# One kernel change: rf rows broadcast by DMA instead of spread by TensorE, and the exponent spread in two 64-row halves

## The chip, the cores and the metric

The kernel runs on one core of a Trainium2 chip. The metric is the device time of one execution in microseconds (us); lower is better. The kernel before takes 4600.35 us, the median of 3 runs (4597.83 to 4600.59).

## What is computed

64 graphs of 128 nodes with 128 features pass through four graph layers (a GCN, a GRU run over the nodes, a second GCN and a SchNet-like layer), each followed by a residual sum and a layer norm, all in fp32. The change touches the last layer. For each graph, with A = E = adj:

```
g[i,j,:] = exp(coeff * (E[i,j] - offsets)^2)          # 64 offsets
h[i,j,:] = ssp(g[i,j,:] @ W1.T + b1)                  # 128 features; ssp(x) = softplus(x) - ln 2
rf[j,:]  = r[j,:] @ Wa.T
y[i,f]   = sum_j rf[j,f] * (h[i,j,:] @ W2.T + b2)[f] * A[i,j]^2
out      = ssp(y @ Wd1.T + bd1) @ Wd2.T + bd2
```

## The kernel before, in words

The program is a row of blocks, one stage after the other. What comes ahead of the last layer (loads, first GCN, projections and GRU, second GCN) is touched only in the loads: there the weights of the exponent's product are built (wk, L183 to L208), transposed by TensorE (L180) and copied as bf16 into half (L218). In the GRU stage GpSimd cuts each graph's exponent into 8 bf16 parts (L585 to L609), which go to DRAM (e_parts).

**Preparing stage (L756 to L882).** It handles two graphs at a time, 32 pairs, double buffered. VectorE normalises x (x3), GpSimd squares adj (a2, L804) and writes x back (L805), TensorE transposes x3 (L820) and multiplies by Wa (ps_f, L837). ScalarE copies the product as fp32 (rfs, L856) and as bf16 (cut part 0, L857); VectorE and GpSimd make two more bf16 parts of the rest (L874, L881, L809). SyncE stores a2 (L783) and, three pairs late, the three parts of rf (L788). rfs cannot be written again until the parts' DMAs have landed (act.wait_ge(rf_out...), L855). At its head GpSimd fills rows 0 to 31 of e_ring with ones (L796).

**Main stage (L885 to L1092).** A step is one group of 8 rows j of one graph against all 128 nodes i, so 16 groups a graph (GPB) and 1024 steps in all; adj is symmetric, so the roles of i and j can be exchanged. Every engine walks the steps in order (all_groups), each with a lag that its step function fixes (FIRST 1, RF 2, SOFT 2, H 3, OUT 4). For group k:

- TensorE, spread (L981): one bf16 product of 18 rows of e_ring by half gives the exponent of 64 offsets for two halves of the group, 512 columns in PSUM (ps_e). rf_spread (L989): two 3-row bf16 products with ones (partitions 32 to 34 and 64 to 66) lay 8 rows of rf on all partitions of PSUM (ps_rf, 1024 columns).
- ScalarE: gauss = exp(ps_e) (L1051), ex = exp(ps_v + b1) (L1045), ex = ln(0.5 ex + 0.5) (L1054).
- TensorE, first (L971): two fp32 products of 64 rows by 512 columns give ps_v (L977).
- VectorE, in this order in its step: h = max(ps_v + b, ex) of group k-3 (L1075), the cap min(ex, 2^60) of group k-2 (L1080), once a graph the sum of ps_y into y (evacuate, L1066), then ws = ps_rf * W2 of group k-3 (L1087).
- GpSimd: ha = h * a2 of group k-3 (L1034). It waits for h_ok, for the a2 rows and for the cap of group k-2.
- TensorE, outer (L998): 8 fp32 products of 128 by 128 by 128 of ws and ha, summed in ps_y (L1006).

All DMAs are issued by SyncE. load_a2 (L942) lays 8 rows of a2 on all partitions, 512 KB a group, into one of 4 slots, once ha of four groups ago is done. load_e (L926) brings the exponent parts and the rf parts of 8 groups in 10 DMAs. The order is the program's: within a graph, groups 0 to 15, with load_e before groups 4 and 12 (L951).

The step of GpSimd and the order of VectorE's last three instructions matter to what follows:

```
pool.wait_ge(h_ok, k + 1)
if live(SOFT):
    pool.wait_ge(cap_ok, k + 2)
nc.gpsimd.tensor_tensor(ha[:, u, :], h[:, u, :], a2[:, u, :], ALU.mult).then_inc(ha_ok, 1)
...
nc.vector.tensor_scalar_min(ex[:, v, :], ex[:, v, :], EXP_CAP).then_inc(cap_ok, 1)
...
nc.vector.tensor_tensor(ws[:, w, :]..., ps_rf[:, :]..., w2_rows, ALU.mult).then_inc(ws_ok, 1)
```

Of the kernel before, what the change touches and what calls it, by code (L numbers as in the profile page):

```python
# [63 lines left out]
def build(nc, B, x, adj, adjt, weights, w1t, columns, rows, halves, out, parts):  # L64
# [6 lines left out]
    rf_parts = parts.rearrange("t b j f -> (t b) j f").rearrange("(b t) j f -> b t j f", t=3)  # L71

    ctx = ExitStack()
    with ctx:
# [678 lines left out]
        e_ring = big[:, 0:HG * 512].bitcast(BF16).rearrange("p (s c) -> p s c", s=2)  # L753
        y_all = big[:, B * P:2 * B * P]

        with ExitStack() as cx, nc.Block() as block:  # L756
# [20 lines left out]
            def _(sp):  # L777
                def body(g, u, live):
                    b = 2 * g if isinstance(g, int) else sp.snap(2 * g)
                    b3 = 2 * g - 6 if isinstance(g, int) else sp.snap(2 * g - 6)  # L780
# [450 lines left out]
```

## Time and profile before

| what | value |
|---|---|
| median of 3 runs | 4600.35 us |
| the profiled execution | 4597.55 us |
| its span in the profile | 4595.8 us |
| TensorE busy | 4192.4 us, 91% |
| VectorE busy | 3735.2 us, 81% |
| ScalarE busy | 3051.9 us, 66% |
| GpSimd busy | 2934.7 us, 64% |
| DMA queue of SyncE | 599.88 MB, 39.1% of 16 engines |

The span runs from the first to the last instruction of the profile; the execution's own time is 1.75 us longer. Busy shares are means over stages of different kinds. The main stage takes about three quarters of the span, and the rows further down are mostly from it. Engines: PE is TensorE (PEld its weight loads), DVE VectorE, ACT ScalarE, POOL GpSimd, SP SyncE; "SPq" marks a DMA's issue. L12 is line 12 of the kernel.

### The profile page before, as it was taken

How to read it: one execution, taken by the hardware profiler on the slowest of the kernel's cores; microseconds unless marked ns; L12 is line 12 of the kernel's file. 1: busy time of each engine (PE TensorE's matmuls, PEld its weight loads, DVE VectorE, ACT ScalarE, POOL GpSimd, SP SyncE). 2: the span in 40 equal slices, each digit the busy share in tenths (PEclk: the TensorE clock that was granted, in tenths of full speed). 3: DMA queues.
4: the chain of work that ended last, by engine and by line, in shares of the span. 5: the costliest groups of instructions: out<-in, count | busy, mean ns of one | idle time of the engine just before them, and what ended most of it. 6: DMA issues, size and time to landing. Idle time of an engine off the chain costs nothing. (4 is left out here: it accounts for less than half of the span.)

```text
span 4595.8 us, 92445 instructions
## 1 busy us (share of the span) xinstructions
PE 4192.4 (91%) x27042; PEld 2923.4 (64%) x27042; DVE 3735.2 (81%) x4932; ACT 3051.9 (66%) x4202; POOL 2934.7 (64%) x2245
## 2 busy tenths in 40 slices
PE   7877775469999999999999999999999999999994
PEld 6767664336666666666666666666666666666662
DVE  5345557249999999999999999999999999999986
ACT  3333343137777777777777777777777777777771
POOL 2278864236666676667666766676666666766670
PEclk9965557569999999999999999999999999999997
DMA  3011110134444444444444444444444444444441
GB/s 87 0 30 41 41 34 13 50 100 160 161 161 161 159 161 161 158 162 161 161 160 160 162 161 159 161 162 161 159 160 160 163 159 160 162 162 159 160 146 37
DMA packets 287427, 601.84 MB, mean 131 GB/s; under 512 B 112928, under 2 KB 151968, under 8 KB 287264
## 3 DMA queue, kind: packets, MB, share of 16 engines
q1 hardware_dynamic: 286800, 599.88, 39.1%
q10 hardware_dynamic: 592, 1.58, 0.1%
q8 instruction: 12, 0.20, 0.0%
q14 instruction: 23, 0.19, 0.0%
HBM read 569.91 MB, written 31.46 MB: 131 GB/s over the span
## 5 line engine op out<-in xcount | busy, mean ns | idle before, releaser
L1034 POOL TENSOR_TENSOR big<-big,adj_t 128x1024 f32<-128x1024 f32 x1024 | 2425.4, 2369 | 1078.8 <-DVE big L1080 1078.8
L1006 PE MATMUL l_ps_y<-big,adj_t 128*128 128x128 f32 x16384 | 2101.4, 281 | 0.0
L1006 PEld LDWEIGHTS l_ps_y<-big,adj_t 128*128 128x128 f32 x16384 | 1906.7, 192 | 231.8 <-issue 231.8
L1045 ACT ACTIVATE big<-l_ps_v,col 128x1024 f32<-128x1024 f32 x1024 | 1141.4, 1115 | 461.3 <-PE l_ps_v L977 461.3
L1075 DVE SCALAR_TENSOR_TENSOR big<-l_ps_v,b_ln,big 128x1024 f32<-128x1024 f32 x1024 | 1313.7, 1283 | 26.0 <-ACT big L1054 1.1
L1054 ACT ACTIVATE big<-big 128x1024 f32<-128x1024 f32 x1024 | 1082.4, 1057 | 305.6 <-DVE big L1080 305.6
L1087 DVE TENSOR_TENSOR adj_t<-l_ps_rf,wt 128x1024 f32<-128x1024 f32 x1024 | 1246.2, 1217 | 0.0
L977 PE MATMUL l_ps_v<-big,w 64*128 64x512 f32 x4096 | 1159.9, 643 | 4.2 <-ACT big L1051 4.2
L1080 DVE TENSOR_SCALAR big<-big 128x1024 f32<-128x1024 f32 x1024 | 709.8, 693 | 255.5 <-ACT big L1045 249.4
L1051 ACT ACTIVATE big<-l_ps_e 128x512 f32<-128x512 f32 x1024 | 604.0, 590 | 5.5 <-PE l_ps_e L986 5.5
L986 PEld LDWEIGHTS l_ps_e<-big,half 18*128 18x128 bf16 x1024 | 92.5, 90 | 789.1 <-issue 778.6
L994 PE MATMUL l_ps_rf<-big,ones_bf 3*128 3x512 bf16 x2048 | 397.7, 385 | 17.2 <-DVE adj_t L1087 17.2
L986 PE MATMUL l_ps_e<-big,half 18*128 18x512 bf16 x1024 | 394.7, 385 | 10.2 <-DMA big<-adj_parts_dram 10.2
L977 PEld LDWEIGHTS l_ps_v<-big,w 64*128 64x128 f32 x4096 | 309.0, 185 | 129.1 <-ACT big L1051 6.2
L551 PE MATMUL gru_ps_r<-gru_h,wt 128*128 128x64 f32 x256 | 88.0, 447 | 95.1 <-DVE gru_h L510 95.1
L498 DVE SCALAR_TENSOR_TENSOR gru_t<-gru_ps_m,col,gru_r 128x64 f32<-128x64 f32 x128 | 36.4, 284 | 163.7 <-ACT big L519 81.9
L523 ACT ACTIVATE gru_r<-gru_ps_r 128x64 f32<-128x64 f32 x128 | 28.7, 224 | 207.6 <-PE gru_ps_r L551 207.6
L551 PEld LDWEIGHTS gru_ps_r<-gru_h,wt 128*128 128x128 f32 x256 | 64.0, 311 | 118.9 <-DVE gru_h L510 118.9
L829 PE MATMUL l3p_ps_q<-l3p_a,l3p_rfs 128*128 128x128 f32 x128 | 38.5, 456 | 102.8 <-ACT l3p_rfs L856 102.8
L874 DVE TENSOR_TENSOR l3p_rest<-l3p_rfs,l3p_cut 128x256 f32<-128x256 f32 x32 | 13.6, 426 | 137.8 <-ACT l3p_cut L857 136.3
L856 ACT COPY l3p_rfs<-l3p_ps_f 128x256 f32<-128x256 f32 x32 | 11.9, 373 | 166.9 <-DMA adj_parts_dram<-l3p_cut 163.1
L403 DVE TENSOR_TENSOR l_proj<-l_ps_p,row 128x384 f32<-128x384 f32 x64 | 35.7, 558 | 103.9 <-PE l_ps_p L416 102.4
(146 smaller groups left out, 2923.0 us busy)
## 6 DMA issues: line engine op xcount, KB each, us to landing
adj_t<-a_rows_dram SPq DMA_DIRECT2D x1024, 512.0 KB, 3.6
e_parts_dram<-gru_cut SPq DMA_DIRECT2D x64, 256.0 KB, 2.6
big<-e_parts_dram SPq DMA_DIRECT2D x1024, 16.0 KB
adj_parts_dram<-l3p_cut SPq DMA_DIRECT2D x96, 64.0 KB, 1.6
big<-adj_parts_dram SPq DMA_DIRECT2D x256, 24.0 KB
a_rows_dram<-l3p_a SPq DMA_DIRECT2D x32, 128.0 KB, 1.8
out_dram<-x_all SPq DMA_DIRECT2D x16, 256.0 KB, 2.3
wt<-in_weights_dram ACTq DMA_DIRECT2D x1, 1088.0 KB, 5.2
```

Source lines behind the costliest of these rows:

```text
L551: nc.tensor.matmul(ps_r[:, u, 0:B], wt[:, WHR, :], before, start=False, stop=True).then_inc(r_mm, 1)
L977: last = nc.tensor.matmul(ps_v[:, u, side * 512:(side + 1) * 512], w1[half_p, :], gauss[half_p, u, :], start=True, stop=True)
L986: nc.tensor.matmul(ps_e[:, :], half[:, :], e_ring[0:E_ROWS, s // HG, s % HG * 512:(s % HG + 1) * 512], start=True, stop=True).then_inc(e_m ...
L994: last = nc.tensor.matmul(ps_rf[:, hf * 512:(hf + 1) * 512], ones_bf[p3, :], e_ring[p3, s // HG, s % HG * 512:(s % HG + 1) * 512], start=T ...
L1006: last = nc.tensor.matmul(ps_y[:, 0:P], ws[:, u, c], ha[:, u, c], start=s == 0 and j == 0, stop=s == GPB - 1 and j == ROWS - 1)
L1034: nc.gpsimd.tensor_tensor(ha[:, u, :], h[:, u, :], a2[:, u, :], ALU.mult).then_inc(ha_ok, 1)
L1045: nc.scalar.activation(ex[:, u, :], ps_v[:, u, :], ACT.Exp, bias=col[:, C_B1:C_B1 + 1]).then_inc(ev_ok, 1)
L1051: nc.scalar.activation(gauss[:, v, :], ps_e[:, :], ACT.Exp).then_inc(g_ok, 1)
L1054: nc.scalar.activation(ex[:, u, :], ex[:, u, :], ACT.Ln, scale=0.5, bias=0.5).then_inc(ln_ok, 1)
L1075: nc.vector.scalar_tensor_tensor(h[:, w, :], ps_v[:, u, :], b1_ln2[:, 0:1], ex[:, u, :], ALU.add, ALU.max).then_inc(h_ok, 1)
L1080: nc.vector.tensor_scalar_min(ex[:, v, :], ex[:, v, :], EXP_CAP).then_inc(cap_ok, 1)
L1087: nc.vector.tensor_tensor(ws[:, w, :].rearrange("p (j f) -> p j f", f=P), ps_rf[:, :].rearrange("p (j f) -> p j f", f=P), w2_rows, ALU.mul ...
```

## The change

1. rf is no longer cut in three parts. The preparing stage stores the fp32 rows rfs (rf_rows), one pair late, in one DMA a pair. The cut, its buffers and its waits are gone.
2. In the main stage load_rows issues two DMAs a group, 512 KB each: 8 rows of rf laid on all partitions (once ws of four groups ago is done), then the a2 rows as before. rf_spread and ps_rf are gone; ws (L1087) is now the product of rf in SBUF and W2 in SBUF, and VectorE waits for the rf DMA of its slot.
3. The exponent parts lie in two halves: rows q*64 to q*64+17 of e_ring hold half of a group's columns each. load_e issues 16 DMAs of half size for 8 groups instead of 8 + 2. spread is two 64-row bf16 products of 256 columns instead of one 18-row product of 512. half and wk have all 128 columns; the ones are laid in all 128 rows of e_ring, which is half as long.
4. gauss and ex are buffers of their own, ws lies in big, rf where ws was.

```diff
-    rf_parts = parts.rearrange("t b j f -> (t b) j f").rearrange("(b t) j f -> b t j f", t=3)
+    rf_rows = nc.dram_tensor("rf_rows_dram", (B, P, P), F32).ap()
...
-        half = sb("half", [E_ROWS, P], BF16)
-        ones_bf = sb("ones_bf", [P, P], BF16)
+        half = sb("half", [P, P], BF16)
...
-            wk = cx.enter_context(nc.sbuf_tensor("ld_wk", [P, E_ROWS // 2, 2], F32))
+            wk = cx.enter_context(nc.sbuf_tensor("ld_wk", [P, P // 2, 2], F32))
...
-                nc.tensor.matmul(ps_wk[0:E_ROWS, 0:P], wk[:, :, :].rearrange("p a h -> p (a h)"), ident,
+                nc.tensor.matmul(ps_wk[:, 0:P], wk[:, :, :].rearrange("p a h -> p (a h)"), ident,
...
+                    for a in (0, 4, 5):
+                        nc.vector.tensor_copy(wk[g, a, side:side + 1], kc[g, 1:2])
...
+                nc.vector.tensor_tensor(wk[:, ONES_ROW // 2, 1:2], kc[:, 3:4], kc_hi[:, :], ALU.subtract).then_inc(wk_step, 1)
+                dve.wait_ge(wk_step, 6)
+                nc.vector.tensor_copy(wk[:, NG // 2:NG // 2 + E_ROWS // 2, :], wk[:, 0:E_ROWS // 2, :]).then_inc(wk_ok, 1)
...
-                nc.vector.tensor_copy(half[:, :], ps_wk[0:E_ROWS, 0:P])
+                nc.vector.tensor_copy(half[:, :], ps_wk[:, 0:P])
...
-        e_ring = big[:, 0:HG * 512].bitcast(BF16).rearrange("p (s c) -> p s c", s=2)
+        e_ring = big[:, 0:HG * 256].bitcast(BF16).rearrange("p (s c) -> p s c", s=2)
...
                     if live(0):
                         sp.wait_ge(sq_ok, g + 1)
                         sp.dma_start(graphs2(a2_rows, b), apart(a2[:, u, :])).then_inc(a2_out[u], 16)
-                    if live(3):
-                        j, v = g - 3, 1 - u
-                        sp.wait_ge(lo_ok, j + 1)
-                        for part in range(3):
-                            sp.dma_start(graphs2(rf_parts[:, part], b3), apart(cut[:, v, part, :])).then_inc(rf_out[v], 16)
-                run_steps(sp, PAIRS, 3, body)
+                    if live(1):
+                        j, v = g - 1, 1 - u
+                        sp.wait_ge(rfs_ok, j + 1)
+                        sp.dma_start(graphs2(rf_rows, b1), apart(rfs[:, v, :])).then_inc(rf_out[v], 16)
+                run_steps(sp, PAIRS, 1, body)
                 for u in range(2):
                     sp.wait_ge(a2_out[u], 16 * ((PAIRS + 1 - u) // 2))
-                    sp.wait_ge(rf_out[u], 48 * ((PAIRS + 1 - u) // 2))
+                    sp.wait_ge(rf_out[u], 16 * ((PAIRS + 1 - u) // 2))
...
-                nc.gpsimd.memset(e_ring[0:32, :, :], 1.0)
+                nc.gpsimd.memset(e_ring, 1.0)
...
-                    if live(3):
-                        j, v = g - 3, 1 - u
-                        pool.wait_ge(mid_ok, j + 1)
-                        nc.gpsimd.tensor_tensor(cut[:, v, 2, :], rest[:, v, :], cut[:, v, 1, :], ALU.subtract).then_inc(lo_ok, 1)
-                run_steps(pool, PAIRS, 3, body)
+                run_steps(pool, PAIRS, 0, body)
...
-                            pe.wait_ge(hi_ok, j - 1)
+                            pe.wait_ge(rfs_ok, j - 1)
...
                             act.wait_ge(q_ok, j - 1)
-                            act.wait_ge(rest_ok, j - 1)
-                            act.wait_ge(rf_out[v], j * 24 - v * 24)
+                            act.wait_ge(rf_out[v], j * 8 - v * 8)
                         nc.scalar.copy(rfs[:, v, :], ps_f[:, v, 0:2 * P]).then_inc(rfs_ok, 1)
-                        nc.scalar.copy(cut[:, v, 0, :], ps_f[:, v, 0:2 * P]).then_inc(hi_ok, 1)
                 run_steps(act, PAIRS, 1, body)
...
-                    if live(2):
-                        j = g - 2
-                        dve.wait_ge(rfs_ok, j + 1)
-                        dve.wait_ge(hi_ok, j + 1)
-                        if is_later(j, 2):
-                            dve.wait_ge(lo_ok, j - 1)
-                        nc.vector.tensor_tensor(rest[:, u, :], rfs[:, u, :], cut[:, u, 0, :], ALU.subtract).then_inc(rest_ok, 1)
                     if live(3):
                         i = g - 3
                         dve.wait_ge(q_ok, i + 1)
                         nc.vector.tensor_scalar(duo(y_all, i), ps_q[:, 1 - u, 0:2 * P], col[:, C_B2:C_B2 + 1], None, ALU.mult).then_inc(y_ok, 1)
-                    if live(2):
-                        dve.wait_ge(rest_ok, j + 1)
-                        nc.vector.tensor_copy(cut[:, u, 1, :], rest[:, u, :]).then_inc(mid_ok, 1)
                 run_steps(dve, PAIRS, 3, body)
...
-        FIRST, RF, SOFT, H, OUT = 1, 2, 2, 3, 4
...
-            gauss = big[:, 4096:5120].rearrange("p (u c) -> p u c", u=2)
-            ex = big[:, 5120:7168].rearrange("p (u c) -> p u c", u=2)
+            gauss = cx.enter_context(nc.sbuf_tensor("l3_gauss", [P, 2, 512], F32))
+            ex = cx.enter_context(nc.sbuf_tensor("l3_ex", [P, 2, 1024], F32))
+            a2, rf = (adj_t[:, n * 4096:(n + 1) * 4096].rearrange("p (u c) -> p u c", u=SLOTS) for n in range(2))
             h, ha = (big[:, 2 * B * P + n * 4096:2 * B * P + (n + 1) * 4096].rearrange("p (u c) -> p u c", u=SLOTS) for n in range(2))
-            a2, ws = (adj_t[:, n * 4096:(n + 1) * 4096].rearrange("p (u c) -> p u c", u=SLOTS) for n in range(2))
-            ps_e = cx.enter_context(nc.psum_tensor("l3_ps_e", [P, 512], F32))
+            ws = big[:, HG * 256:HG * 256 + 4096].rearrange("p (u c) -> p u c", u=SLOTS)
+            ps_e = cx.enter_context(nc.psum_tensor("l3_ps_e", [P, 2, 512], F32))
             ps_v = cx.enter_context(nc.psum_tensor("l3_ps_v", [P, 2, 1024], F32))
-            ps_rf = cx.enter_context(nc.psum_tensor("l3_ps_rf", [P, 1024], F32))
...
-            E_DMAS = E_PARTS + 2
+            rf_in = [cx.enter_context(nc.semaphore(f"l3_rf_in{u}")) for u in range(SLOTS)]
+            E_DMAS = 2 * E_PARTS
...
+                    src = parts_of(e_parts, b)[:, rows].rearrange("t (s h q r) i -> t q h s (r i)", h=2, q=2, r=HALF // 2)
                     for part, row0 in enumerate(E_ROW):
-                        sp.dma_start(e_ring[row0:row0 + 2, side, :].rearrange("h (s c) -> h s c", c=512),
-                                     src[part, rows].rearrange("(s h r) i -> h s (r i)", h=2, r=HALF)).then_inc(e_in[side], 16)
-                    src = parts_of(rf_parts, b)[:, rows].rearrange("t (s h r) f -> h t s (r f)", h=2, r=HALF)
-                    for hf in range(2):
-                        row0 = 32 + 32 * hf
-                        sp.dma_start(e_ring[row0:row0 + 3, side, :].rearrange("t (s c) -> t s c", c=512),
-                                     src[hf]).then_inc(e_in[side], 16)
...
+                    k, u = b * GPB + s, s % SLOTS
+                    rows = slice(s * ROWS, (s + 1) * ROWS)
+                    if is_later(k, SLOTS):
+                        sp.wait_ge(ws_ok, k - SLOTS + 1)
+                    sp.dma_start(rf[:, u, :].rearrange("p (j f) -> p j f", f=P),
+                                 graph(rf_rows, b)[rows].partition_broadcast(P)).then_inc(rf_in[u], 16)
                     if is_later(k, SLOTS):
                         sp.wait_ge(ha_ok, k - SLOTS + 1)
-                    src = graph(a2_rows, b)[s * ROWS:(s + 1) * ROWS]
-                    sp.dma_start(a2[:, s % SLOTS, :].rearrange("p (j i) -> p j i", i=P),
-                                 src.partition_broadcast(P)).then_inc(a2_in[s % SLOTS], 16)
+                    sp.dma_start(a2[:, u, :].rearrange("p (j i) -> p j i", i=P),
+                                 graph(a2_rows, b)[rows].partition_broadcast(P)).then_inc(a2_in[u], 16)
...
-                        load_a2(b, s)
+                        load_rows(b, s)
...
-                    nc.tensor.matmul(ps_e[:, :], half[:, :], e_ring[0:E_ROWS, s // HG, s % HG * 512:(s % HG + 1) * 512],
-                                     start=True, stop=True).then_inc(e_mm, 1)
-
-                def rf_spread(s, k):
-                    if is_later(k, 1):
-                        pe.wait_ge(ws_ok, k)
-                    for hf in range(2):
-                        p3 = slice(32 + 32 * hf, 35 + 32 * hf)
-                        last = nc.tensor.matmul(ps_rf[:, hf * 512:(hf + 1) * 512], ones_bf[p3, :],
-                                                e_ring[p3, s // HG, s % HG * 512:(s % HG + 1) * 512], start=True, stop=True)
-                    last.then_inc(rf_mm, 1)
+                    for q in range(2):
+                        p64 = slice(q * NG, (q + 1) * NG)
+                        last = nc.tensor.matmul(ps_e[:, q, 0:256], half[p64, :], e_ring[p64, s // HG, s % HG * 256:(s % HG + 1) * 256],
+                                                start=True, stop=True)
+                    last.then_inc(e_mm, 1)
...
-                    if live(RF):
-                        c, r, k = back(b, s, RF)
-                        rf_spread(r, k)
...
-                        nc.scalar.activation(gauss[:, v, :], ps_e[:, :], ACT.Exp).then_inc(g_ok, 1)
+                        nc.scalar.activation(gauss[:, v, :].rearrange("p (q c) -> p q c", q=2), ps_e[:, :, 0:256], ACT.Exp).then_inc(g_ok, 1)
...
-                        dve.wait_ge(rf_mm, k + 1)
+                        dve.wait_ge(rf_in[w], c * (16 * (GPB // SLOTS)) + 16 * (r // SLOTS + 1))
                         if is_later(k, SLOTS):
                             dve.wait_ge(y_mm, k - SLOTS + 1)
                         nc.vector.tensor_tensor(ws[:, w, :].rearrange("p (j f) -> p j f", f=P),
-                                                ps_rf[:, :].rearrange("p (j f) -> p j f", f=P), w2_rows, ALU.mult).then_inc(ws_ok, 1)
+                                                rf[:, w, :].rearrange("p (j f) -> p j f", f=P), w2_rows, ALU.mult).then_inc(ws_ok, 1)
```

## Rows read from the trace of the kernel before

**Rows 1.** The trace by windows: busy us (instructions) of each engine, clock, DMA share, GB/s

```profile
1003.00:4477.00 3474.00, 3456.83 (x23468) 2310.59 (x23467) 3173.72 (x3124) 2712.26 (x3059) 2416.62 (x1021) 1.00 0.47 160
290.00:500.00 210.00, 160.21 (x670) 147.63 (x670) 112.88 (x402) 67.93 (x335) 186.78 (x502) 0.50 0.17 42
```

**Rows 2.** The timeline of one main-stage step: start us, us, engine, line, operation [idle before <-releaser]

```profile
2803.99 1.13 PE L977 MATMUL l_ps_v<-big,w 64*128 64x512 f32 x4
2804.77 1.28 DVE L1075 SCALAR_TENSOR_TENSOR big<-l_ps_v,b_ln,big 128x1024 f32<-128x1024 f32 x1
...
2805.05 0.39 PE L986 MATMUL l_ps_e<-big,half 18*128 18x512 bf16 x1
2805.06 0.39 PE L994 MATMUL l_ps_rf<-big,ones_bf 3*128 3x512 bf16 x2
2805.17 1.11 ACT L1045 ACTIVATE big<-l_ps_v,col 128x1024 f32<-128x1024 f32 x1 [0.43 <-PE l_ps_v L977]
...
2805.37 2.05 PE L1006 MATMUL l_ps_y<-big,adj_t 128*128 128x128 f32 x16
2806.18 0.59 ACT L1051 ACTIVATE big<-l_ps_e 128x512 f32<-128x512 f32 x1
...
2806.32 0.69 DVE L1080 TENSOR_SCALAR big<-big 128x1024 f32<-128x1024 f32 x1 [0.26 <-ACT big L1045]
2806.92 1.22 DVE L1087 TENSOR_TENSOR adj_t<-l_ps_rf,wt 128x1024 f32<-128x1024 f32 x1
2807.04 1.06 ACT L1054 ACTIVATE big<-big 128x1024 f32<-128x1024 f32 x1 [0.27 <-DVE big L1080]
2807.09 2.37 POOL L1034 TENSOR_TENSOR big<-big,adj_t 128x1024 f32<-128x1024 f32 x1 [0.99 <-DVE big L1080]
```

**Rows 3.** The cap's line L1080 over the run: ns min/median/max, first and last start

```profile
L1080 DVE TENSOR_SCALAR big<-big x1024: 679/694/696, 989.4 to 4474.1; 128x1024 f32<-128x1024 f32 x171
```

**Rows 4.** Timeline of the GRU stage, VectorE and GpSimd alone; last, the line L504

```profile
481.66 0.43 POOL L595 TENSOR_TENSOR gru_e_re<-gru_e_u,gru_cut 128x128 f32<-128x128 f32 x1
481.72 0.45 DVE L504 TENSOR_TENSOR gru_omz<-gru_ones_b,gru_z 128x64 f32<-128x64 f32 x1
...
484.77 0.21 DVE L504 TENSOR_TENSOR gru_omz<-gru_ones_b,gru_z 128x64 f32<-128x64 f32 x1
...
L504 DVE TENSOR_TENSOR gru_omz<-gru_ones_b,gru_z x128: 210/332/460, 262.1 to 660.5; 128x64 f32<-128x64 f32 x128
```

**Rows 5.** Timeline of the second GCN's end, and of the preparing stage's head

```profile
759.04 0.40 POOL L673 COPY x_all<-l_x 128x256 f32 x1
...
761.09 0.70 POOL L673 COPY x_all<-l_x 128x256 f32 x1
761.12 0.41 DVE L746 TENSOR_TENSOR x_all<-l_t,x_all 128x256 f32<-128x256 f32 x1
...
768.70 6.92 POOL L796 MEMSET big<- 32x8192 bf16 x1 [6.91 <-POOLq L224]
768.74 7.02 DVE L258 TENSOR_SCALAR l3p_x<-x_all,mean,rstd 128x128 f32<-128x128 f32 x2 [0.31 <-PEq L224]
```

**Rows 6.** DMA view of 2800 to 3000 us: packets, MB, share; KB each, us to landing

```profile
q1 hardware_dynamic: 9896, 32.24, 46.6%
...
adj_t<-a_rows_dram SPq DMA_DIRECT2D x59, 512.0 KB, 3.6
```

**Rows 7.** Preparing stage: L856 over the run, its waits in total, its first two instructions

```profile
L856 ACT COPY l3p_rfs<-l3p_ps_f x32: 372/373/373, 778.2 to 973.0; 128x256 f32<-128x256 f32 x32
...
ACT l3p_rfs L856 <- DMA adj_parts_dram<-l3p_cut: 163.1, 29, 5.7
...
778.23 0.37 ACT L856 COPY l3p_rfs<-l3p_ps_f 128x256 f32<-128x256 f32 x1 [0.51 <-PE l3p_ps_f L837]
...
780.63 0.37 ACT L856 COPY l3p_rfs<-l3p_ps_f 128x256 f32<-128x256 f32 x1 [1.48 <-PE l3p_ps_f L837]
```

**Rows 8.** SyncE's queue at the head of the main stage: issues of exponent parts

```profile
978.71 2.46 SPq L934 DMA_DIRECT2D big<-e_parts_dram  x8
```

More of the change, by code:

```diff
@@ L185, in _ @@
                 nc.vector.memset(ones[:, :], 1.0).then_inc(ones_ok, 1)
-                nc.vector.memset(ones_bf[:, :], 1.0)
                 nc.vector.memset(wk[:, :, :], 0.0).then_inc(wk_step, 1)
@@ L761, in ps @@
                 return cx.enter_context(nc.psum_tensor("l3p_" + name, [P, 2, 512], F32))
-            x3, x3t, rfs, a2, rest = (tmp(n, [P, 2, 2 * P]) for n in ("x3", "x3t", "rfs", "a2", "rest"))
-            cut = tmp("cut", [P, 2, 3, 2 * P], BF16)
+            x3, x3t, rfs, a2 = (tmp(n, [P, 2, 2 * P]) for n in ("x3", "x3t", "rfs", "a2"))
             ps_t, ps_f, ps_q = ps("ps_t"), ps("ps_f"), ps("ps_q")
-            n_ok, cp_ok, sq_ok, hi_ok, rest_ok, mid_ok, lo_ok, t_ok, xt_ok, f_ok, rfs_ok, q_ok, y_ok = (
+            n_ok, cp_ok, sq_ok, t_ok, xt_ok, f_ok, rfs_ok, q_ok, y_ok = (
                 cx.enter_context(nc.semaphore("l3p_" + n))
-                for n in ("n_ok", "cp_ok", "sq_ok", "hi_ok", "rest_ok", "mid_ok", "lo_ok", "t_ok", "xt_ok", "f_ok", "rfs_ok", "q_ok", "y_ok"))
+                for n in ("n_ok", "cp_ok", "sq_ok", "t_ok", "xt_ok", "f_ok", "rfs_ok", "q_ok", "y_ok"))
             rf_out = [cx.enter_context(nc.semaphore(f"l3p_rf_out{u}")) for u in range(2)]
@@ L779, in body @@
                     b = 2 * g if isinstance(g, int) else sp.snap(2 * g)
[L780 removed]
+                    b1 = 2 * g - 2 if isinstance(g, int) else sp.snap(2 * g - 2)
                     if live(0):
@@ L893, in build @@
             ps_v = cx.enter_context(nc.psum_tensor("l3_ps_v", [P, 2, 1024], F32))
-            ps_rf = cx.enter_context(nc.psum_tensor("l3_ps_rf", [P, 1024], F32))
             ps_y = cx.enter_context(nc.psum_tensor("l3_ps_y", [P, 512], F32))
-            (e_mm, g_ok, v_mm, ev_ok, cap_ok, ln_ok, h_ok, rf_mm, ws_ok, ha_ok, y_mm, y_ev) = (
+            (e_mm, g_ok, v_mm, ev_ok, cap_ok, ln_ok, h_ok, ws_ok, ha_ok, y_mm, y_ev) = (
                 cx.enter_context(nc.semaphore("l3_" + n))
-                for n in ("e_mm", "g_ok", "v_mm", "ev_ok", "cap_ok", "ln_ok", "h_ok", "rf_mm", "ws_ok", "ha_ok", "y_mm", "y_ev"))
+                for n in ("e_mm", "g_ok", "v_mm", "ev_ok", "cap_ok", "ln_ok", "h_ok", "ws_ok", "ha_ok", "y_mm", "y_ev"))
@@ L930, in load_e, with load_rows @@
                         sp.wait_ge(e_mm, (b - 1) * GPB + (side + 1) * HG)
[L931 to L932 removed]
+                    src = parts_of(e_parts, b)[:, rows].rearrange("t (s h q r) i -> t q h s (r i)", h=2, q=2, r=HALF // 2)
                     for part, row0 in enumerate(E_ROW):
[L934 to L944 removed]
+                        for q in range(2):
+                            at_row = q * NG + row0
+                            sp.dma_start(e_ring[at_row:at_row + 2, side, :].rearrange("h (s c) -> h s c", c=256),
+                                         src[part, q]).then_inc(e_in[side], 16)
+                def load_rows(b, s):
+                    k, u = b * GPB + s, s % SLOTS
[4 more added lines that the diff above has]
+                                 graph(rf_rows, b)[rows].partition_broadcast(P)).then_inc(rf_in[u], 16)
                     if is_later(k, SLOTS):
                         sp.wait_ge(ha_ok, k - SLOTS + 1)
[L947 to L949 removed]
+                    sp.dma_start(a2[:, u, :].rearrange("p (j i) -> p j i", i=P),
+                                 graph(a2_rows, b)[rows].partition_broadcast(P)).then_inc(a2_in[u], 16)
                 def loads(b, more):
@@ L985, in spread @@
                         pe.wait_ge(g_ok, k)
-                    nc.tensor.matmul(ps_e[:, :], half[:, :], e_ring[0:E_ROWS, s // HG, s % HG * 512:(s % HG + 1) * 512],
-                                     start=True, stop=True).then_inc(e_mm, 1)
-                def rf_spread(s, k):
-                    if is_later(k, 1):
-                        pe.wait_ge(ws_ok, k)
-                    for hf in range(2):
-                        p3 = slice(32 + 32 * hf, 35 + 32 * hf)
-                        last = nc.tensor.matmul(ps_rf[:, hf * 512:(hf + 1) * 512], ones_bf[p3, :],
-                                                e_ring[p3, s // HG, s % HG * 512:(s % HG + 1) * 512], start=True, stop=True)
-                    last.then_inc(rf_mm, 1)
+                    for q in range(2):
+                        p64 = slice(q * NG, (q + 1) * NG)
+                        last = nc.tensor.matmul(ps_e[:, q, 0:256], half[p64, :], e_ring[p64, s // HG, s % HG * 256:(s % HG + 1) * 256],
+                                                start=True, stop=True)
+                    last.then_inc(e_mm, 1)
                 def outer(b, s, k):
```

9 lines of the change are left out of this document (1 added, 8 removed).

## The prediction

> **What bounds the kernel now.** I read the windows first. From 1003 to 4477 us the kernel is in its main stage, and there TensorE is busy 3456.8 of 3474 us, at full clock, while VectorE is busy 91%, ScalarE 78%, GpSimd 70% and the DMA engines 47% [rows 1]. So three quarters of the time is 1024 equal steps bound by TensorE, and a TensorE saving shows at once, until the next limit. The mean step is (4474.1 - 989.4)/1023 = 3.406 us [rows 3]; an ordinary one takes 3.36 (GpSimd's 2.37 and the 0.99 that it idles ahead of it), and 63 steps in which y is evacuated are longer.
>
> The timeline of one step says what fills it [rows 2]. TensorE: first (L977), then spread (L986) and rf_spread (L994), then outer (L1006), which begins 0.32 us after spread and fills the rest. spread and both rf products start within 0.01 us and take 0.39 each: on different rows of the array they run side by side, so rf_spread costs TensorE nothing of its own. VectorE: h 1.28, cap 0.69, ws 1.22, with 0.26 idle: its floor is 3.36 - 0.26 = 3.10. GpSimd: 2.37, started just behind the cap (2806.32 + 0.69 = 2807.01, start 2807.09). The reader should see one more thing there: ws (2806.92 to 2808.14) runs beside GpSimd's ha for a microsecond and neither is stretched. h does so too. Today both have one input in PSUM and one in SBUF. The cap, whose input is in SBUF, never runs beside ha.
>
> **What an operation with both inputs in SBUF does beside GpSimd.** No such VectorE instruction stands in the main stage, so I looked in the earlier stages. In the GRU, L504 takes 0.21 alone; where GpSimd's L595 (481.66 to 482.09) began first, L504 starts at 481.72 and takes 0.45, so it ends at 482.17, 0.08 after GpSimd. The line has a minimum of 210, a median of 332 and a maximum of 460 ns over 128 instructions, so this repeats [rows 4]. The other way round, a GpSimd copy takes 0.40 alone and 0.70 where VectorE's L746 (both inputs in SBUF) runs from 761.12 to 761.53: it ends at 761.79, 0.26 after VectorE. And a VectorE pair with one SBUF input, the normalise L258, waits out GpSimd's whole memset of 6.92 us and ends 0.14 after it [rows 5]. So the one that comes second is held until the other is done, and only its start-up, some 0.13 to 0.14 us (0.21 - 0.08, 0.40 - 0.26), is hidden in the wait. This is the same for an instruction as the cap (a tensor_scalar from SBUF to SBUF, as L258 is) and for the two-SBUF kind.
>
> **The change, part by part.**
>
> *ws from SBUF.* With rf in SBUF, ws gets both inputs from SBUF, and becomes one of three instructions in a step that exclude each other: cap, ws, ha. The order follows from the program. While ha runs, VectorE does h and then stands at the cap. When ha is done the cap goes, start-up hidden: 0.69 - 0.13 = 0.56. ws starts 0.60 behind the cap's start today (2806.92 - 2806.32), that is 0.08 before the cap ends, and GpSimd is released 0.08 after the cap ends: ws wins. It ends at 0.56 - 0.08 + 1.22 = 1.70. ha, waiting, ends 2.37 - 0.14 = 2.23 later. A step is 3.93 us; I take 3.92. Its lower bound comes from more overlap at the three handoffs, 0.19 in all (each of the two DVE instructions hands over before its last write, by at most the 0.08 seen between cap and ws): 3.73. The upper bound is the three durations end to end, 0.69 + 1.22 + 2.37 = 4.28. I take the value near the lower end, since rows 4 and 5 show the hidden start-up in both directions.
>
> By the Trainium skill, page "SBUF — State Buffer", section "Who interferes with whom", a VectorE instruction with two SBUF inputs and a GpSimd instruction that reads SBUF share one port pair, and the second to issue blocks until the first has finished. Taken as whole durations this would make the step 4.28 and the kernel about 5450 us; the trace agrees with the blocking (0.45 against 0.21), but not that all of a duration is paid again.
>
> *The evacuation.* Once a graph VectorE has the sum of ps_y between cap and ws. There GpSimd is released first, ha runs first, ws after it, and the next h (1.28) stands behind ws with nothing running of the three: 63 times 1.3 = 82 us extra. (In the step of today that event is inside the 3.406.)
>
> Main stage: 1023 x 3.92 + 82 = 4092 against 4474.1 - 989.4 = 3485: **+607 us**. Lower bound 3.73: +413; upper 4.28: +975.
>
> *TensorE.* spread becomes two 256-column products on rows 0 to 63 and 64 to 127. first is made of two such products of 64 rows each, and spread beside rf_spread shows such pairs side by side, so I expect half of 512 columns at full clock, 0.107 us less a step (256 / 2.4). TensorE then needs 3.25 of 3.92: the saving is off the path and worth 0. If the pair ran one after the other it would still need only 3.36, covered too. rf_spread's wait for ws goes; nothing replaces it on TensorE.
>
> *The other chains in a step of 3.92.* ScalarE's three are 1.11 + 0.59 + 1.06 = 2.76. ln starts at the cap's end and is done (0.56 + 1.06) just as ws is (1.70), so h does not wait. gauss ends 2.8 us after the ln ahead of it, first follows, then spread and outer (3.25 in all), once every 3.92. None is late.
>
> *DMA.* A group loads 1024 KB instead of 512. Today 161 GB/s (32.24 MB in 200 us) take 46.6% of the engines [rows 6], so they could move about 345 GB/s. 1.07 MB a step (with the exponent parts) then need 3.1 us, under 3.92: hidden, while that holds. SyncE now waits for ws and for ha of four groups ago and issues twice. Behind that wait stand only later loads, and a load has almost four steps (15 us) for 3.6 us of landing. 32 issues of exponent parts a graph instead of 20, at 2.46/8 = 0.31 us [rows 8], put 5 us ahead of a group's rows at two places a graph: within the 15. At the head of the stage the first exponent product waits for 6 issues more: **+2 us**. The weights' extra copies lie under the loads of adj and x: 0.
>
> *Preparing stage.* From pair to pair L856 takes (973.0 - 778.2)/31 = 6.28 us, and 163.1 us of it is ScalarE waiting for the stores of the parts. The first two, before that wait exists, are 780.63 - 778.23 = 2.40 apart [rows 7]. After the change rfs is stored one pair late in one DMA, not after three more instructions and three DMAs, so I take 2.40: 31 x 3.88 = **-120 us**. Between 0 (the store's wait stays as long) and -120; the start-up pair has today's cut in it, so the upper end is nearest. The memset holds VectorE for 6.92 us for 8192 columns; it has 4096 left: **-3.5 us**.
>
> *Sum.* 607 - 120 - 3.5 + 2 = +485.5 us. The profiled execution took 4597.55 us, 2.8 below the median of the runs, so 5083 for it and **5086 us** against the median; I say 5085. With the bounds of the step: 413 - 121.5 gives 4892, 975 - 121.5 gives 5454; without the preparing stage's gain 5205 at 3.92.
>
> **The rivals.** No change here is one within 0.2% (9 us), about what a measurement of this kernel can tell.
>
> A. *No exclusion for this pair.* If ws (128x1024, one input broadcast) could run beside ha as it does now, TensorE stays the bound at 3.36 - 0.107 = 3.25, above VectorE's 3.10 and above the DMA's 3.1: 1023 x 0.107 = 109 us less, with the preparing stage 4600 - 109 - 121.5 = **4370 us**, or 4478 if the two spread products do not overlap. For it: h and ws run beside ha today. Against: rows 4 and 5, where each two-SBUF instruction met is held. It decides from a step of (3485 + 121.5)/1023 = 3.52 us down: above it the kernel is slower, below it faster. Chance 0.09, and 0.01 for a step near 3.52, at which the two stages cancel.
>
> B. *DMA becomes the bound.* Both loads read the same few rows 128 times, and the 345 GB/s are worked out from a share, not seen. If only half of what is idle today can be used, (161 + 345)/2 = 253 GB/s, a step is 1.07/0.253 = 4.23 us and the kernel 4600 + 1023 x 4.23 - 3485 - 121.5 = **5320 us**. For it: a load of 512 KB already takes 3.6 us to land [rows 6]. Against: the share of 46.6%. It decides under 273 GB/s (1.07 MB in 3.92 us). Chance 0.05.
>
> C. *TensorE's clock.* With 0.67 us idle in a step it may be granted half (1.2 GHz) at times: in the GRU it is busy 76% and has 0.50, in the main stage, busy 99.5%, it has 1.00, and no row lies between [rows 1]. At a mean of 0.83 or more the idle time absorbs it; at 0.75 a step needs 3.25/0.75 = 4.33 and the kernel 4600 + 1023 x 4.33 - 3485 - 121.5 = **5420 us**, lower clocks more. Chance 0.05.
>
> **How the numbers follow.** The forecast (exclusion, 3.73 to 4.28) has 0.80, A 0.09, cancelling 0.01, B 0.05, C 0.05. The range runs from 4860, a little under the lowest of the forecast's own, to 5460, its highest, and takes in B and part of C; it leaves out A, the lower clocks of C and what the bounds may have missed. Faster 0.09, same 0.01, slower 0.90.
>
> **What the profile would show.** Right: GpSimd's ha recorded at about 3.3 us instead of 2.37, or ha at 2.37 and ws or the cap stretched; the cap's mean near 1.6 us instead of 0.69, because it waits behind h for ha; ws still near 1.2 in ordinary steps and about 3.2 once a graph; cap starts 3.9 us apart; TensorE about 83% busy in the stage; L856 near 2.4 us from pair to pair. A step at 3.25 with ws and ha overlapping unstretched makes the prediction wrong and A right; a step over 4.3 with VectorE idle ahead of ws for a DMA is B; a stage clock under 0.85 is C.

## The result, and the profile after

The changed kernel takes 5070.68 us (median; 5066.83 to 5073.48, 4 runs) against 4600.39 for the kernel before: ratio 1.1023, 95% interval 1.1004 to 1.1042. It is 10% slower. The prediction was 5085, range 4860 to 5460.

The profiled execution has a span of 5071.7 us against 4595.8, 475.9 more. It comes apart like this, from the cap's first and last start (the row of before is [rows 3]):

```profile
L1053 DVE TENSOR_SCALAR l_ex<-l_ex x1024: 675/1570/1592, 843.5 to 4938.5; 128x1024 f32<-128x1024 f32 x171
```

| stretch | before, us | after, us | difference | predicted |
|---|---|---|---|---|
| up to the first cap | 989.4 | 843.5 | -145.9 | -121.5 |
| first to last cap | 3484.7 | 4095.0 | +610.3 | +607 |
| from the last cap to the end | 121.7 | 133.2 | +11.5 | 0 |

One ordinary step of the main stage, from the timeline (start, us, engine, line, operation, [idle before <-releaser]); it answers to [rows 2]. The cap is L1053, ws L1060, h L1048, ha L1007, first L959, spread L970, outer L982:

```profile
2803.51 1.57 DVE L1053 TENSOR_SCALAR l_ex<-l_ex 128x1024 f32<-128x1024 f32 x1
2803.81 1.13 PE L959 MATMUL l_ps_v<-l_gauss,w 64*128 64x512 f32 x4 [0.68 <-ACT l_gauss L1024]
...
2804.78 0.28 PE L970 MATMUL l_ps_e<-big,half 64*128 64x256 bf16 x2
...
2804.98 2.05 PE L982 MATMUL l_ps_y<-big 128*128 128x128 f32 x16
2805.00 1.21 DVE L1060 TENSOR_TENSOR big<-adj_t,wt 128x1024 f32<-128x1024 f32 x1
...
2805.16 3.27 POOL L1007 TENSOR_TENSOR big<-big,adj_t 128x1024 f32<-128x1024 f32 x1 [0.63 <-DVE l_ex L1053]
...
2806.21 1.28 DVE L1048 SCALAR_TENSOR_TENSOR big<-l_ps_v,b_ln,l_ex 128x1024 f32<-128x1024 f32 x1
...
2807.41 1.57 DVE L1053 TENSOR_SCALAR l_ex<-l_ex 128x1024 f32<-128x1024 f32 x1
```

From cap to cap it is 2807.41 - 2803.51 = 3.90 us. ws begins 0.16 before ha is released and takes its ordinary 1.21; ha is recorded at 3.27 instead of 2.37: it stands behind ws until 2806.21 and ends at 2808.43, 2.22 after it. The next cap is recorded from 2807.41, behind h, and ends at 2808.98, 0.55 after ha. So ws, ha and cap go one after the other: 1.13 us from the cap's end to the end of ws, 2.22 to the end of ha, 0.55 to the end of the next cap, each with its start-up hidden behind the one ahead.

Once a graph it goes another way (start, us, as above; L1039 is the evacuation):

```profile
2770.95 1.48 DVE L1053 TENSOR_SCALAR l_ex<-l_ex 128x1024 f32<-128x1024 f32 x1
...
2772.36 0.28 DVE L1039 TENSOR_TENSOR big<-l_ps_y,big 128x128 f32 x1
...
2772.51 2.36 POOL L1007 TENSOR_TENSOR big<-big,adj_t 128x1024 f32<-128x1024 f32 x1 [0.63 <-DVE l_ex L1053]
2772.56 3.40 DVE L1060 TENSOR_TENSOR big<-adj_t,wt 128x1024 f32<-128x1024 f32 x1
...
2775.88 1.27 DVE L1048 SCALAR_TENSOR_TENSOR big<-l_ps_v,b_ln,l_ex 128x1024 f32<-128x1024 f32 x1
2777.07 0.68 DVE L1053 TENSOR_SCALAR l_ex<-l_ex 128x1024 f32<-128x1024 f32 x1
...
2777.83 3.28 POOL L1007 TENSOR_TENSOR big<-big,adj_t 128x1024 f32<-128x1024 f32 x1 [2.96 <-DVE l_ex L1053]
```

ha is released while VectorE is in the evacuation, takes its 2.36 us unhindered, and now ws is the one recorded long, 3.40. h stands behind it, and GpSimd idles 2.96 until the next cap. Over the stage that is 4095.0 - 1023 x 3.90 = 105 us beyond the ordinary steps, 1.67 in each of 63 graphs.

The windows of the main stage and of the stage behind it (its row of the kernel before is the third), and the lines of the preparing stage (rfs's copy L848 and the memset L793: ns min/median/max, first and last start):

```profile
846.00:4942.00 4096.00, 3381.34 (x22486) 2387.51 (x22482) 4016.55 (x3133) 2618.00 (x3068) 3287.43 (x1023) 0.97 0.75 266
4951.00:5071.00 120.00, 53.24 (x160) 29.96 (x160) 69.11 (x200) 20.95 (x34) 0.00 (x0) 0.61 0.12 35
...
4482.00:4595.00 113.00, 45.94 (x160) 25.96 (x160) 69.36 (x201) 20.93 (x34) 0.00 (x0) 0.70 0.13 37
...
L848 ACT COPY l3p_rfs<-l3p_ps_f x32: 372/373/374, 774.1 to 829.4; 128x256 f32<-128x256 f32 x32
...
L793 POOL MEMSET big<- x1: 3512/3512/3512, 767.9 to 767.9; 128x4096 bf16 x1
```

In the main stage TensorE is busy 83%, at a mean granted clock of 0.97. The DMA engines are busy 75% for 266 GB/s. VectorE shows 98% busy, but in an ordinary step 0.88 of 3.90 us is the cap's waiting (1.57 recorded, 0.69 before): a blocked instruction counts as busy. In the preparing stage a pair takes (829.4 - 774.1)/31 = 1.78 us instead of 6.28 [rows 7].

### The profile page after: what moved, and what is told of

Read it like the earlier page. It is cut to its first block and busy times, and to the rows that moved or that the text cites. A ratio compares the mean times of both kernels' runs of the same rounds, so it can differ in the third digit from the quotient of the medians.

```text
span 5071.7 us, 94450 instructions
## 1 busy us (share of the span) xinstructions
PE 4081.7 (80%) x26018; PEld 2975.2 (59%) x26018; DVE 4539.9 (90%) x4868; ACT 2944.0 (58%) x4170; POOL 3777.3 (74%) x2213
## 5 line engine op out<-in xcount | busy, mean ns | idle before, releaser
L1007 POOL TENSOR_TENSOR big<-big,adj_t 128x1024 f32<-128x1024 f32 x1024 | 3292.1, 3215 | 826.1 <-DVE l_ex L1053 804.9
L982 PEld LDWEIGHTS l_ps_y<-big 128*128 128x128 f32 x16384 | 1964.0, 196 | 587.6 <-issue 474.1
L982 PE MATMUL l_ps_y<-big 128*128 128x128 f32 x16384 | 2161.3, 286 | 21.3 <-DVE big L1039 17.2
L1027 ACT ACTIVATE l_ex<-l_ex 128x1024 f32<-128x1024 f32 x1024 | 1085.1, 1060 | 1415.2 <-DVE l_ex L1053 1415.2
L959 PE MATMUL l_ps_v<-l_gauss,w 64*128 64x512 f32 x4096 | 1192.4, 658 | 697.6 <-ACT l_gauss L1024 493.0
L1053 DVE TENSOR_SCALAR l_ex<-l_ex 128x1024 f32<-128x1024 f32 x1024 | 1480.1, 1445 | 59.5 <-ACT l_ex L1018 58.5
L1060 DVE TENSOR_TENSOR big<-adj_t,wt 128x1024 f32<-128x1024 f32 x1024 | 1379.9, 1348 | 0.0
L1048 DVE SCALAR_TENSOR_TENSOR big<-l_ps_v,b_ln,l_ex 128x1024 f32<-128x1024 f32 x1024 | 1314.0, 1283 | 33.5 <-ACT l_ex L1027 13.1
L1018 ACT ACTIVATE l_ex<-l_ps_v,col 128x1024 f32<-128x1024 f32 x1024 | 1125.3, 1099 | 65.1 <-PE l_ps_v L959 65.0
L959 PEld LDWEIGHTS l_ps_v<-l_gauss,w 64*128 64x128 f32 x4096 | 321.6, 190 | 882.5 <-ACT l_gauss L1024 576.0
L1024 ACT ACTIVATE l_gauss<-l_ps_e 128x512 f32<-128x512 f32 x1024 | 601.2, 587 | 5.6 <-PE l_ps_e L970 5.6
L970 PE MATMUL l_ps_e<-big,half 64*128 64x256 bf16 x2048 | 293.6, 275 | 8.6 <-DMA big<-e_parts_dram 8.6
L970 PEld LDWEIGHTS l_ps_e<-big,half 64*128 64x128 bf16 x2048 | 109.3, 96 | 255.0 <-issue 246.2
```

What stands on the lines that cost most here:

```text
L959: last = nc.tensor.matmul(ps_v[:, u, side * 512:(side + 1) * 512], w1[half_p, :], gauss[half_p, u, :], start=True, stop=True)
L970: last = nc.tensor.matmul(ps_e[:, q, 0:256], half[p64, :], e_ring[p64, s // HG, s % HG * 256:(s % HG + 1) * 256], start=True, stop=True)
L982: last = nc.tensor.matmul(ps_y[:, 0:P], ws[:, u, c], ha[:, u, c], start=s == 0 and j == 0, stop=s == GPB - 1 and j == ROWS - 1)
L1018: nc.scalar.activation(ex[:, u, :], ps_v[:, u, :], ACT.Exp, bias=col[:, C_B1:C_B1 + 1]).then_inc(ev_ok, 1)
L1024: nc.scalar.activation(gauss[:, v, :].rearrange("p (q c) -> p q c", q=2), ps_e[:, :, 0:256], ACT.Exp).then_inc(g_ok, 1)
L1027: nc.scalar.activation(ex[:, u, :], ex[:, u, :], ACT.Ln, scale=0.5, bias=0.5).then_inc(ln_ok, 1)
```

## The experiments

Theory: cap, ws and ha exclude each other because ws now has both inputs in SBUF. Rivals: the doubled DMA traffic, and an exclusion of ws and ha alone. The first four runs part them. before_ws_from_sbuf, after_without_rf_dma, after_small_cap and after_evac_late are one run each, all others four.

**w2_in_psum.** One input of ws goes back to PSUM, the DMAs stay.

```diff
+ps_w2 = cx.enter_context(nc.psum_tensor("l3_ps_w2", [P, 512], F32))
...
-w2_rows = wt[:, W2T, :].unsqueeze(1).to_broadcast([P, ROWS, P])
+nc.vector.tensor_copy(ps_w2[:, 0:P], wt[:, W2T, :]).then_inc(w2_ok, 1)
+dve.wait_ge(w2_ok, 1)
+w2_rows = ps_w2[:, 0:P].unsqueeze(1).to_broadcast([P, ROWS, P])
```

> The changed kernel, with W2 copied once into the free PSUM bank, so that ws has one input in SBUF (rf) and one in PSUM (W2); the two DMAs a group stay. Exclusion theory: ws runs beside ha again, ha back at 2.37 us, TensorE is the bound, a step of 3.25 to 3.30, about 4355 us in all (faster than before by some 5%). DMA theory: nothing changes, 5070 us. In between: if the DMA engines can't give 1.07 MB in 3.25 us (329 GB/s), a step of 3.4 to 3.6 with VectorE or GpSimd idle ahead of a DMA, 4500 to 4700 us.

Measured: 4294.17 us, ratio to the kernel before 0.933 (0.9315 to 0.9346), 61 us below the 4355 expected. Its timeline (ws is L1064, ha L1009, spread L972, outer L984):

```profile
2802.96 1.21 DVE L1064 TENSOR_TENSOR big<-adj_t,l_ps_w 128x1024 f32<-128x1024 f32 x1
...
2803.13 2.37 POOL L1009 TENSOR_TENSOR big<-big,adj_t 128x1024 f32<-128x1024 f32 x1 [0.69 <-DVE l_ex L1057]
2803.18 1.13 PE L961 MATMUL l_ps_v<-l_gauss,w 64*128 64x512 f32 x4
...
2804.14 0.28 PE L972 MATMUL l_ps_e<-big,half 64*128 64x256 bf16 x2
...
2804.35 2.05 PE L984 MATMUL l_ps_y<-big 128*128 128x128 f32 x16
...
2806.33 1.13 PE L961 MATMUL l_ps_v<-l_gauss,w 64*128 64x512 f32 x4
```

ws and ha run side by side again, unstretched, with rf still read from SBUF. That settles it: where W2 lies makes a difference of 5070.68 - 4294.17 = 776.5 us. TensorE's ordinary step is 3.15, below the 3.25 expected: spread to outer 0.21 instead of 0.32, and first to spread 0.96 instead of 1.06, which I had not counted. The mean step is (4165.1 - 841.7)/1023 = 3.25 even so, because of waits for DMAs, which w2_psum_e_in_pieces takes away (99 us). The 4355 had left out that the evacuation steps get shorter too (w2_psum_one_spread below).

**before_ws_from_sbuf.** The other direction, in the kernel before; rf is left out of the result.

```diff
-ps_rf[:, :].rearrange("p (j f) -> p j f", f=P), w2_rows, ALU.mult)
+wt[:, 0:ROWS, :], w2_rows, ALU.mult)
```

> The kernel before, with one thing changed: ws multiplies eight weight matrices in SBUF by W2 instead of ps_rf by W2 (rf is left out of the result); spread, rf_spread and every DMA stay. Exclusion theory: a step of 3.9 us, ha at 3.3, about 4600 + 607 = 5210 us. DMA theory: 4600 us, since no DMA is added.

Measured: 5295.42 us (one run). The timeline shows an ordinary step of 3.91 (caps at 2801.18 and 2805.09) and ha at 3.29, so the exclusion alone, without one byte more of DMA, makes the loss. The 85 us over the expectation are the evacuation's. In this order TensorE's rf_spread waits for ws, and outer stands behind it:

```profile
1060.68 0.28 DVE L1066 TENSOR_TENSOR big<-l_ps_y,big 128x128 f32 x1
1060.84 2.35 POOL L1034 TENSOR_TENSOR big<-big,adj_t 128x1024 f32<-128x1024 f32 x1 [0.63 <-DVE big L1080]
1060.88 3.39 DVE L1087 TENSOR_TENSOR adj_t<-wt 128x1024 f32<-128x1024 f32 x1
...
1064.33 0.39 PE L994 MATMUL l_ps_rf<-big,ones_bf 3*128 3x512 bf16 x2 [2.54 <-DVE adj_t L1087]
```

The mean step is (5166.5 - 989.9)/1023 = 4.08, and the 63 evacuation steps carry 177 us beyond 3.91, where 82 had been reckoned.

**after_without_rf_dma.** The changed kernel without the rf loads; rf is left out of the result.

```diff
-if is_later(k, SLOTS):
-    sp.wait_ge(ws_ok, k - SLOTS + 1)
-sp.dma_start(rf[:, u, :].rearrange("p (j f) -> p j f", f=P),
-             graph(rf_rows, b)[rows].partition_broadcast(P)).then_inc(rf_in[u], 16)
...
-dve.wait_ge(rf_in[w], c * (16 * (GPB // SLOTS)) + 16 * (r // SLOTS + 1))
...
-rf[:, w, :].rearrange("p (j f) -> p j f", f=P), w2_rows, ALU.mult)
+wt[:, 0:ROWS, :], w2_rows, ALU.mult)
```

> The changed kernel without the rf loads; ws reads eight weight matrices in SBUF in their place (rf is left out of the result). Exclusion theory: step 3.90, 5070 us within 15. DMA theory: the step falls toward 3.25 and the kernel toward 4370 us.

Measured: 5069.39 us, against 5070.68. Half of the traffic of the stage costs nothing while the exclusion sets the step.

**after_small_cap.** Is the cap one of the three? It is put on 8 columns of 1024, the rest stays uncapped.

```diff
-nc.vector.tensor_scalar_min(ex[:, v, :], ex[:, v, :], EXP_CAP).then_inc(cap_ok, 1)
+nc.vector.tensor_scalar_min(ex[:, v, 0:8], ex[:, v, 0:8], EXP_CAP).then_inc(cap_ok, 1)
```

> The changed kernel with the cap on 8 of its 1024 columns (the others stay uncapped). If the three exclude each other in one row, the cap's 0.5 us leaves the step: hidden start-ups, ws 1.14 to 1.2, ha 2.23, so 3.4 to 3.5 us a step and 4570 to 4680 us in all. If the cap is not one of the three (only ws and ha exclude each other), the step stays within 0.1 of 3.90 and the kernel near 5070 us.

Measured: 4548.99 us, 21 below the range. The timeline, and the line over the run:

```profile
2804.30 0.96 DVE L1053 TENSOR_SCALAR l_ex<-l_ex 128x8 f32<-128x8 f32 x1
...
2805.18 1.21 DVE L1060 TENSOR_TENSOR big<-adj_t,wt 128x1024 f32<-128x1024 f32 x1
...
2807.68 0.96 DVE L1053 TENSOR_SCALAR l_ex<-l_ex 128x8 f32<-128x8 f32 x1
...
L1053 DVE TENSOR_SCALAR l_ex<-l_ex x1024: 153/971/2273, 843.4 to 4417.1; 128x8 f32<-128x8 f32 x171
```

The step is 3.38, just under the 3.4 expected. The shortest of these caps takes 0.153 us and the median is 0.971, so about 0.8 of it is waiting: a cap of 8 columns is held as one of 1024 is. 3.90 - 3.38 = 0.52 is close to the 0.55 that the whole cap adds with its start-up hidden.

**after_evac_late.** The evacuation behind ws instead of between cap and ws.

```diff
-if s == OUT and is_later(b, 1):
-    evacuate(b - 1)
 if live(H):
...
     rf[:, w, :].rearrange("p (j f) -> p j f", f=P), w2_rows, ALU.mult).then_inc(ws_ok, 1)
+if s == OUT and is_later(b, 1):
+    evacuate(b - 1)
```

> The changed kernel with the evacuation of y behind ws. If the 1.67 us that each such step is longer come from ha going ahead of ws there (ws at 3.4 us once a graph, h behind it), they go, and with them the half clock after it: 63 x 1.3 to 1.7 = 80 to 105 us less, 4965 to 4990 us, and ws's longest is about 1.2 us. If they come from the evacuation itself, about 5070 us.

Measured: 4969.57 us; mean step (4837.0 - 842.1)/1023 = 3.905. The surcharge of the evacuation steps, 100 us, was the order in which the three got their turn, and what followed from the idle time it left. The longest ws is now 2.1 us and not the 1.2 expected, so somewhere it still comes second; the mean step leaves no more than 5 us for that.

The remaining runs start from w2_in_psum, where the next limits show.

**w2_psum_one_spread.** Part 3 of the change undone: one 18-row product of 512 columns, and the exponent parts in 8 DMAs instead of 16 (the edit of the loads isn't shown).

```diff
-for q in range(2):
-    p64 = slice(q * NG, (q + 1) * NG)
-    last = nc.tensor.matmul(ps_e[:, q, 0:256], half[p64, :],
-                            e_ring[p64, s // HG, s % HG * 256:(s % HG + 1) * 256], start=True, stop=True)
+nc.tensor.matmul(ps_e[:, 0, :], half[0:E_ROWS, :],
+                 e_ring[0:E_ROWS, s // HG, s % HG * 512:(s % HG + 1) * 512], start=True, stop=True)
```

> w2_in_psum with part 3 of the change undone: one 18-row spread of 512 columns as before, exponent parts in 8 DMAs. If the two 64-row products run side by side and save TensorE 0.11 to 0.21 us a step, this is 110 to 215 us slower than w2_in_psum, 4405 to 4510 us. If they save nothing, 4294 us.

Measured: 4411.76 us (0.9587 of before, 0.9571 to 0.9603), 118 us over w2_in_psum. Its ordinary step is 3.36 as in the kernel before (first at 2800.48 and 2803.84), so the two halves save TensorE 0.21 a step, 215 us in all. w2_in_psum shows only 118 of them because its 16 issues in a row bring 99 us of DMA waits, which this run with 8 has not: its mean step is (4283.6 - 845.6)/1023 = 3.36 too.

And rf_spread, taken away alone, saves nothing in an ordinary step, as [rows 2] said, but it does in the evacuation steps. First to last cap is 3438.0 us here and 3484.7 in the kernel before. There rf_spread waits for ws, ws stands behind the evacuation (L1066), and outer (L1006) stands behind rf_spread. In the kernel before:

```profile
1053.74 0.29 DVE L1066 TENSOR_TENSOR big<-l_ps_y,big 128x128 f32 x1 [0.58 <-PE l_ps_y L1006]
1053.95 1.21 DVE L1087 TENSOR_TENSOR adj_t<-l_ps_rf,wt 128x1024 f32<-128x1024 f32 x1
1054.57 0.39 PE L986 MATMUL l_ps_e<-big,half 18*128 18x512 bf16 x1
...
1055.22 0.39 PE L994 MATMUL l_ps_rf<-big,ones_bf 3*128 3x512 bf16 x2 [0.27 <-DVE adj_t L1087]
...
1055.54 2.05 PE L1006 MATMUL l_ps_y<-big,adj_t 128*128 128x128 f32 x16
```

spread and rf_spread lie 0.65 us apart there instead of 0.01, once a graph, which is 41 of the 47 us between the two stages.

**w2_psum_no_rf_dma.** w2_in_psum without the rf loads, edit as in after_without_rf_dma; rf is left out of the result.

> w2_in_psum without the rf loads (ws reads eight weight matrices in SBUF and W2 in PSUM; rf is left out of the result). In w2_in_psum GpSimd waits 298 us, 131 times, for an a2 load. If the second load costs time once the exclusion is gone, this falls from 4294 to 4220 to 4250 us, the mean step from 3.25 to 3.19. If TensorE's 3.15 hides those waits, it stays within 10 us of 4294.

Measured: 4199.70 us (0.9126, 0.9111 to 0.9141). The gain of 94 us is larger than the 44 to 74 expected: without the exclusion, the same second load that cost nothing costs 94.

**w2_psum_e_in_pieces.** Rate or order of issue? The loads keep their number and bytes; the exponent parts' issues are dealt out.

```diff
-def load_e(b, side):
+def load_e(b, side, some=range(E_PARTS)):
...
-    for part, row0 in enumerate(E_ROW):
+    for part in some:
+        row0 = E_ROW[part]
...
-if s == HG - SLOTS and is_later(b, 1):
-    load_e(b, 1)
-if s == GPB - SLOTS and more:
-    load_e(after, 0)
 load_rows(b, s)
+if 1 <= s < 5 and is_later(b, 1):
+    load_e(b, 1, (2 * s - 2, 2 * s - 1))
+if HG + 1 <= s < HG + 5 and more:
+    load_e(after, 0, (2 * (s - HG) - 2, 2 * (s - HG) - 1))
```

> w2_in_psum with the 16 issues of exponent parts of each half graph dealt out, four behind each of four groups' loads, instead of 16 in a row (6.6 us of SyncE's queue). If GpSimd's 131 waits for a2 come from that gap in the issues, they go, and it gains 50 to 95 us: 4200 to 4245 us. If they come from the DMA engines' rate (324 GB/s at 87% busy), nothing changes: 4294 us.

Measured: 4195.24 us, ratio 0.912 (0.9105 to 0.9135), 99 us less than w2_in_psum, and the fastest of all. First SyncE's queue, one of GpSimd's waits and the busy tenths of the DMA engines (slices of 5 us from 2800 to 3000 us) in w2_in_psum, then the same tenths and the DMA queue (packets, MB, share of 16 engines) of this kernel:

```profile
2797.06 6.59 SPq L919 DMA_DIRECT2D big<-e_parts_dram  x16
2803.91 0.36 SPq L928 DMA_DIRECT2D adj_t<-rf_rows_dram  x1
...
2810.86 2.36 POOL L1009 TENSOR_TENSOR big<-big,adj_t 128x1024 f32<-128x1024 f32 x1 [2.22 <-DMA adj_t<-a_rows_dram]
...
DMA  4999957999669998499993999939999559997599
```

```profile
DMA  9998999999999998999989999998999999989999
...
q1 hardware_dynamic: 20611, 67.79, 96.2%
```

16 issues in a row kept the row loads from the queue for 6.6 us; about every 26 us (8 steps) the engines' busy share falls to 0.3 to 0.6 in a slice or two, and the loads behind the gap land too late. Dealt out, the gaps are gone. GpSimd's waits for a2 fall from 298.0 us (131) to 22.1 (2, of which 21.3 at the stage's head). The engines are now 96% busy at 339 GB/s, and TensorE is busy 3221 of 3224 us of the stage: two limits at once.

**w2_psum_evac_late** and **w2_psum_both.** The evacuation behind ws, on w2_in_psum and on w2_psum_e_in_pieces.

> w2_in_psum with the evacuation of y behind ws instead of between cap and ws. VectorE no longer stands for outer's end ahead of ws: up to 0.5 us for each of 63 graphs, 4262 to 4290 us. If outer waits as long for y_ev instead, 4294.

> The same, with the evacuation of y behind ws. With the DMA waits gone the evacuation step shows: up to 30 us under w2_psum_e_in_pieces; no difference if outer's wait for y_ev takes the place of VectorE's for y_mm.

Measured: 4291.00 us against 4294.17, and 4201.14 against 4195.24. The first is within the spread of both and the second is no gain, so neither reached the saving that was thought possible. What was worth 100 us under the exclusion is worth nothing without it.

## Why the prediction was right

- **The exclusion.** The step that carried the forecast was that ws, with both inputs in SBUF, would be held by ha and hold it. Shown from both sides, by w2_in_psum and before_ws_from_sbuf. The step of 3.92 measured 3.90, from 0.55 + 1.13 + 2.22 against my 0.56 + 1.14 + 2.23. That start-ups are hidden was right; the upper bound with whole durations, 4.28, is ruled out. The 0.19 of the lower bound doesn't follow from the 0.08 given for it (two handoffs make 0.16, three 0.24); nothing hung on it.
- **The order of the three.** ws ahead of ha in ordinary steps, ha ahead of ws in the evacuation step: as predicted. The surcharge was sized 1.3 us a graph and is 1.67. The missing 0.4 is a term that I left out: TensorE idles 2.56 us there, and from 2777.3 to 2779.5 us its granted clock is 0.50, the lower level (L959 at 2777.30 takes 2.08 instead of 1.13, spread 0.45 instead of 0.28), so the cap once waits 0.40 for ScalarE. In the main stage's +610.3 this surcharge, 23 us more than reckoned, and the ordinary steps, 20 less, cancel.
- **TensorE.** The saving was to be hidden, and is. Its size was 0.21 a step and not 0.107: I counted the columns and not the gap between first and spread, which is 0.10 shorter when both use the same two halves of the array. That is read from the two timelines; why the gap shrinks was not tried. "rf_spread costs TensorE nothing of its own" is wrong for the evacuation steps: w2_psum_one_spread shows 47 us. Under the exclusion both are hidden, but rival A would have come out lower than its 4370: w2_psum_e_in_pieces takes 4195.
- **DMA.** Hidden, as predicted: after_without_rf_dma. The rate of 345 GB/s, worked out from a share, holds: 339 were reached. But that "a load has almost four steps (15 us)" is true only of a 3.9 us step, and the 16 issues take 6.59 us and not 5. At 3.15 a step the run of 16 costs 99 us.
- **Preparing stage.** Predicted -120, measured from the pair times 31 x (6.28 - 1.78) = -139.5. I took 2.40 from the first two pairs and put their length down to the cut. But without the cut the first two copies of rfs are as far apart (L848 starts at 774.06 and 776.60, 2.54 us), so 2.40 was the stage's start-up. The memset gives -3.4; the +2 for the head of the main stage didn't show (from the last copy to the first cap 14.1 us instead of 16.4). Together it is -145.9 instead of -121.5.
- **The end.** +11.5 us, not foreseen. 5.1 of them are the slower last steps (15.5 us from the last cap's start to the first cap of the stage behind, L1118, instead of 10.4), 6.4 lie behind that, in a stage that the change does not touch. There the granted clock is 0.61 (0.70 before) and TensorE is busy 53.24 us instead of 45.94 for the same 160 instructions. That part of the time goes with the clock in the other runs too: 111.0 us at 0.69 in w2_in_psum, 119.5 at 0.58 in w2_psum_one_spread. What sets the clock there stays open.

The errors (-24, +3, +11.5) partly cancel, so the sum, 10 us off, is closer than its terms; that much is luck.

The Trainium skill's rule in "SBUF — State Buffer", section "Who interferes with whom", that of a VectorE instruction with two SBUF inputs and a GpSimd instruction that reads SBUF the second blocks until the first finishes, is borne out by ws and ha in either order (ha at 3.27, ws at 3.40). The cap has one SBUF input and is held as well (1.57 instead of 0.69, 0.96 with 8 columns). What these runs add is that the blocked one does not pay its start-up again (3.90 and not 4.28).

## What to carry to other kernels

When an operand moves from PSUM to SBUF, look at what GpSimd does beside that VectorE instruction: two SBUF inputs there turn parallel work into a queue, here 0.75 us a step against 0.21 saved. One small constant operand left in PSUM (128 columns of one bank) takes the whole loss away and makes the same change 6.7% faster than the kernel before, 8.8% once the loads are issued evenly. Before costing such a step, look for the same pairing in any other stage of the trace, however small its tiles: 64-column instructions of the GRU gave the exclusion and the hidden start-up.
